# The first score matmul of each unit issued twice in a 16-head attention in front of a recurrence

### What does this kernel compute?

```python
def _L0_cond_ref(x, mask, Wq, Wk, Wv, b):
    Q, K, V = (proj(Wq), proj(Wk), proj(Wv))          # each B, 16 heads, 256, 8
    att = jnp.einsum('bhqd,bhkd->bhqk', Q, K) * (1.0 / math.sqrt(Dh))
    att = att + b[0]
    m = mask[:, None, None, :]
    att = att * m + (1.0 - m) * NEG_INF
    att = jax.nn.softmax(att, axis=-1)
    y = jnp.einsum('bhqk,bhkd->bhqd', att, V)
    y = y.transpose(0, 2, 1, 3).reshape(B, T, C)
    return y.transpose(0, 2, 1)

x = x + _L0_cond_ref(x, cond_2048, ...)               # then GRU, Runge-Kutta, attention of one head
```

### Which lines change?

In each unit the matmul of the first 128 queries (t = 0) is issued two times in a row, with the same operands and into the same half of the PSUM bank, each time with start and stop set, so that the second overwrites the first with the same values. The matmul of t = 1 and the signal to VectorE follow as before.

```diff
@@ -991,7 +991,7 @@
                     pe.wait_ge(rest_ready, 8)
                 if m >= 3:
                     pe.wait_ge(mx_ready, m - 2)
-                for t in range(2):
+                for t in (0, 0, 1):
                     mm = nc.tensor.matmul(s_bank[m % 3][:, D * t:D * t + D], qs[at:at + MAX_ROW, hp, b, P * t:P * t + P],
                                           ks[at:at + MAX_ROW, hp, b, :], start=True, stop=True)
                 mm.then_inc(s_ready, 1)
```

### What did one profiled run look like?

How to read it: one execution, slowest core, us unless ns; L and a number is a source line. 1 busy time by engine, 2 the same in 40 slices (tenths; PEclk the granted TensorE clock), 3 DMA queues, 4 the chain that set the end, 5 groups by cost and what they waited for, 6 DMA issues and landing times.

```text
span 1061.5 us, 48688 instructions
## 1 busy us (share of the span) xinstructions
PE 837.9 (79%) x18376; PEld 642.6 (61%) x18376; DVE 821.4 (77%) x5778; ACT 433.9 (41%) x2049; POOL 424.9 (40%) x2094
## 2 busy tenths in 40 slices
PE   4579999999967777777777777777777777777797
PEld 2334444443357777777777777777777777777575
DVE  5655555553059999999999999999999999999566
ACT  3234334444244444444444444444444444444331
POOL 3100000000045556555555555655555555556200
PEclk9555555555765555555555555555555555555699
DMA  4333331000000000000000000000000000000000
GB/s 145 51 51 52 52 50 33 3 3 2 1 2 4 4 4 4 4 4 4 4 5 4 4 4 4 4 4 4 4 4 4 4 5 4 4 4 4 2 11 31
DMA packets 8873, 15.68 MB, mean 15 GB/s; under 512 B 3392, under 2 KB 6270, under 8 KB 8510
## 3 DMA queue, kind: packets, MB, share of 16 engines
q1 hardware_dynamic: 7374, 11.13, 5.6%
q10 hardware_dynamic: 1264, 1.44, 0.4%
HBM read 4.62 MB, written 1.26 MB: 6 GB/s over the span
## 4 chain that ended last, share of the span: by engine, by line
DVE 57%; PE 25%; ACT 8%; issue 5%; SPq 3%; DMA 1%; POOL 0%; POOLq 0%; DVEq 0%; ACTq 0%
DVE tst L611 7%; DVE tst L615 6%; PE psum L1010 6%; PE psum L1024 6%; DVE cub L620 5%; ACT tst L447 5%; DVE base L628 5%; PE psum L995 5%; DVE u L606 4%; DVE p L631 4%; DVE gsum L600 3%; SPq L303 3%; ACT rz L429 3%; DVE q L634 2%; PE psum L1080 2%
## 5 line engine op out<-in xcount | busy, mean ns | idle before, releaser
L920 PE MATMUL psum<-tst,cpl_parts 128*128 128x8 bf16 x12288 | 411.9, 169 | 156.2 <-ACT tst L447 155.8
L920 PEld LDWEIGHTS psum<-tst,cpl_parts 128*128 128x128 bf16 x12288 | 370.6, 104 | 189.6 <-ACT tst L447 188.4
L904 PE MATMUL psum<-hst,whh_parts 128*128 128x24 bf16 (+2 forms) x4608 | 158.7, 174 | 7.5 <-DVE hst L596 2.7
L806 DVE TENSOR_REDUCE mx<-psum 128x2 f32<-128x512 f32 x128 | 87.2, 690 | 93.6 <-PE psum L995 93.2
L904 PEld LDWEIGHTS psum<-hst,whh_parts 128*128 128x128 bf16 x4608 | 143.1, 104 | 15.5 <-ACT psum L425 3.2
L447 ACT ACTIVATE tst<-q 128x16 f32<-128x16 f32 x256 | 55.3, 216 | 177.5 <-DVE q L634 177.5
L611 DVE TENSOR_TENSOR tst<-tst 128x16 f32<-128x16 f32 x512 | 93.6, 183 | 29.1 <-ACT tst L447 19.9
L407 POOL MEMSET qs<- 64x512 f32 x1 | 0.5, 519 | 267.2 <-ACT ks L545 267.2
L615 DVE TENSOR_TENSOR tst<-tst 128x16 f32<-128x16 f32 x512 | 99.7, 195 | 0.1
L995 PE MATMUL psum<-ks,qs 51*128 51x256 bf16 x256 | 79.6, 416 | 13.3 <-DMA ks<-k_parts 12.5
L628 DVE SCALAR_TENSOR_TENSOR base<-cub,lin 128x16 f32<-128x16 f32 x512 | 85.7, 167 | 0.2
(11 more groups left out here) (172 smaller groups left out, 1576.8 us busy)
## 6 DMA issues: line engine op xcount, KB each, us to landing
qs<-q_parts SPq DMA_DIRECT2D x96, 32.0 KB
ks<-k_parts SPq DMA_DIRECT2D x96, 32.0 KB
mask<-in_cond ACTq DMA_DIRECT2D x1, 1024.0 KB, 5.2
xn<-in_x SPq DMA_DIRECT2D x1, 1024.0 KB, 7.3
result<-qs SPq DMA_DIRECT2D x8, 128.0 KB, 1.7
whh<-in_L_cond_W_hh SPq DMA_DIRECT2D x1, 768.0 KB
q_parts<-in_L_cond_W_ih SPq DMA_DIRECT2D x1, 768.0 KB, 4.4
cpl<-in_L_cond_coupling SPq DMA_DIRECT2D x1, 256.0 KB
```

Of the source, the lines that this page charges most:

```text
L806: nc.vector.tensor_reduce(mx[:, h % 2, 2 * b:2 * b + 2], s_bank[m % 3].rearrange("p (t k) -> p t k", t=2), AX.X, ALU.max).then_inc(mx_read ...
L904: mm = nc.tensor.matmul(gh_ps[:, j, 0:g, :], whh_parts[:, w, k, P * j:P * j + P], h_up[:, 0:g, k, :], start=(w == 0 and k == 0), stop=(w = ...
L920: mm = nc.tensor.matmul(couple_ps[:, o, :], cpl_parts[:, w, k, P * o:P * o + P], t_up[:, g, k, :], start=(g == 0 and w == 0 and k == 0), s ...
```

### How fast was the old version?

| what | before |
|---|---|
| median of 3 runs (lowest, highest) | 1062.46 us (1061.97, 1065.26) |
| the profiled execution: its time, its span | 1063.42 us, 1061.5 us |
| TensorE matmuls busy | 837.9 us, 79% of the span |
| VectorE busy | 821.4 us, 77% |
| ScalarE busy | 433.9 us, 41% |
| L995, the scores of the first attention | 256 matmuls, 79.6 us busy, 416 ns each |
| L1010, the transposed scores | 256 matmuls, 77.9 us busy, 409 ns each |
| L806, the row maxima on VectorE | 128 reductions, 87.2 us busy, 690 ns each |
| first and last start of a matmul of L995 | 46.7 and 247.5 us |

### What happened to the run time?

The edit cost 2.0% of the run time.

The changed kernel takes 1083.16 us, the median of 4 runs (1080.99 to 1086.61), against 1062.22 us for the kernel before (1061.06 to 1065.26): 20.9 us more, a ratio of 1.0196 with a 95% interval of 1.016 to 1.0231. Later sets of runs have their own executions of the kernel before beside them, so its median differs a little from set to set. The profiled execution of the changed kernel took 1082.05 us, with a span of 1080.0 us.

What follows compares the result with a forecast made beforehand. TensorE was taken to bound the attention, busy 12.59 of 13.60 us. 16 units pay nothing and 112 pay 0.213 us each: 1062.46 + 23.9 = 1086.4 us, range 1083.0 to 1089.5.

Steps and rivals of the forecast that it cites:

- The units issued ahead are free: First 16 attention units: VectorE paces them at 0.60 us each; a later 3.44 us TensorE wait swallows the added 0.6 us.
- The wait for VectorE's normalised results (ynorm) is pushed, not shrunk: Steady attention: TensorE's wait of about 1.01 us per eight units starts after the score pair, so it hides no added matmul.
- Nothing changes behind the attention: Projections after the attention: no change, though an earlier or later clock rise may move the time a microsecond or two.
- 112 full prices: Attention units after the first 16: each pays one added 256-column matmul, 0.213 us, 23.9 us in all.
- a lift that brings some 67 us: Attention: denser stream lifts the clock, units near 1.1 us instead of 1.70, about 995 us; given little, 0.05 for faster.
- The reason against a lift: Steady attention: 12.59 of 13.60 us busy did not lift the clock, and the added matmul uses the same 51 rows.

### Why was the prediction right, and what it left out?

**What set the outcome.** The main cause of the measured 20.9 us is that TensorE sets the pace of the attention and that each added matmul of 256 columns holds it for 0.2125 us at the granted 1.2 GHz, in the 112 of the 128 units that find no wait to hide in: 23.8 us in all, of which short rises of the clock gave some back. Eight units take 15.26 us instead of 13.56, and 1.70 / 8 = 0.2125. With the matmul issued three times they take 16.97 us, and with half of its columns 14.42. So at this clock it is paid per column and per copy. The Trainium skill, in TensorE: Matmul & The Clock Gate, Back-to-back issue gap, gives N / 1.2 ns at the low clock, which is 213 ns for 256 columns; the traces agree.

**The units issued ahead are free: right.** The prediction let the first 16 units pay nothing, because VectorE sets their pace and TensorE waits for stacked keys behind them. Doubling in those units alone measured a ratio of 1.001 (0.9995 to 1.0025), and the wait shrank from 3.44 to 2.67 us. In the changed kernel it is 16.0 us from the first score matmul to the 17th unit, as before.

**The wait for VectorE's normalised results (ynorm) is pushed, not shrunk: right.** It is 1.0 us ahead of each transpose of the row maxima and 13.1 us in all, before and after. That it lies on the path was shown by the kernel before with that transpose one unit later: the wait fell to 1.4 us and the time by 12.3 us.

**Nothing changes behind the attention: right.** From the start of the gate projections to the end it is 788.2 us before and 787.9 after. That two traces agree so well is partly luck: over the eight traces of all the kernels run, none of which changes anything there, this part took 783.0 to 790.1 us.

**The term that was left out.** The prediction was 1086.4 us, 3.2 us above the median. The median of 1083.16 us lies only 0.16 us inside the range of 1083.0 to 1089.5, and two of the four executions lie below it, so that it fell inside is in part luck. The prediction summed 112 full prices, 23.9 us, and treated the clock as all or nothing: either 0.50 throughout, or a lift that brings some 67 us. What happened lies between. In the trace of the changed kernel the clock rose to 2.4 GHz twice inside the attention, for a few microseconds each, and gave back 5.3 us; in a second trace of the same kernel it rose at two other places and gave back 4.3 us. With these added back, the projections start 24.1 and 24.2 us later than before, against 23.9 predicted; 0.3 and 0.4 us of it are there before the first score matmul, which leaves 23.8.

The measured gap between the medians is 20.9 us in one set of runs and 19.1 us in the other, so 3 to 5 us less than the full price, as the rises of the two traces would have it. For the executions without a trace only the granted clock averaged over the whole span is on record. In six executions of the changed kernel it was 0.557 and 0.558 for the fastest two (1083.08 and 1083.24 us) and 0.552 and 0.551 for the slowest two (1088.21 and 1090.12). In 13 of the kernel before it was 0.558 for the fastest (1058.34 us) and 0.550 to 0.552 for the slowest six. In 12 others it followed less well: the fastest, at 1057.63 us, had 0.553. So both kernels probably have rises in some executions, but where these lay, and how much of the scatter comes from behind the attention, is not shown.

**The reason against a lift was only partly sound.** The prediction argued that a stream busy for 12.59 of 13.60 us had not lifted the clock, and that the added 51-row matmul is like its neighbours. The small chance that it gave to a lift of the whole attention was borne out. But the changed kernel, with the same kind of matmul, did show rises, and the kernel before, in its one trace, none.

**What makes the clock rise stays open.** With the pause taken out, matmuls were busy for 75.69 of 76.60 us and the clock stayed at 0.50, so a busier stream alone did not lift it. More copies did not either: with the matmul issued three times, the one trace has no rise in the steady part, and one only after the last scores. An added matmul over all 128 rows brought none, but it brought pauses with it. Rises in the steady part were seen in both traces of the doubled matmul and in the one with half of its columns, at other times each, and in none of the five other traces, that of the kernel before among them. The Trainium skill, in TensorE: Matmul & The Clock Gate, What's actually happening, ties the clock to how busy TensorE has been recently. By the busy share of the profile the kernel without the pause would be the one to rise, and it stayed at 0.50; the measurement decides.

### What carries over to other kernels?

Where an engine sets the pace, price an added instruction by the distance between the starts of its neighbours (0.2125 us), not by the duration on the page of the profile (0.416 us), and count only the units that no other wait shelters. A time that scatters by some microseconds may hide short rises of the clock and a scatter of the parts that were not changed (here 783.0 to 790.1 us behind the attention), so measure steady stretches with an instruction that comes once per period, at a known clock, before reading a price out of medians. A short wait that comes back in every round of a loop that TensorE sets adds up: 1.0 us in every eight units was 13.1 us, and issuing one transpose a unit later was worth 12.3 us.

### What did the hardware show that was not expected?

A bfloat16 matmul of 128 rows and 256 columns, put between matmuls of 54 and 51 rows, cost 0.44 us where a 51-row one of the same columns cost 0.2125: at each change of height the weight load begins only with its matmul, and the distance from start to start is 0.57 us instead of 0.43 and 0.32 instead of 0.21. Between the score matmuls of 51 and 54 rows the load begins 0.21 us ahead and adds nothing. And the clock rose to 2.4 GHz for about 3 to 7 us in the midst of a stream that otherwise ran at 1.2 GHz for some 200 us, near 94 and 164 us in one trace and near 200 and 270 us in another of the same kernel.
